# A routing stage whose rstd moves from Pool to ACT, with statistics ten steps ahead and the fill ahead of x

## The diff under test

In the first routing stage rstd is no longer computed on Pool by `pow`. DVE computes the aggregate, the negated mean and the variance plus eps (`dve_moments`), ACT computes `exp(-0.5 * ln(v))` one step later (`act_rstd`), and DVE the factors another step later (`dve_factors`). The statistics stand ten steps ahead instead of four, and ACT's loop begins at step -10. The rings of the factors hold four batches instead of three, in both routing stages. Pool zeroes the fill's source and then only scatters. On the queue of x, quarters 4 to 7 each follow four fills, and quarters 8 to 11 follow all fills; before, quarters 4 to 7 preceded the fills and 8 to 11 stood among the first eight.

```diff
--- before.py
+++ after.py
@@ -37,7 +37,7 @@
 RW = H + 4
 
 BIG = 3 << 20
-XR = 3
+XR, RR = 3, 4
 NQ4 = NT // 4
 
 
@@ -177,8 +177,8 @@
                 gt = CH * max(hi - lo for lo, hi in groups)
                 self.bs = s([P, 2, gt, 6])
                 self.mv = s([P, 2, gt, 2])
-                self.rb, self.nb, self.ve, self.mn = (s([P, XR, TB]) for _ in range(4))
-                self.s1, self.s2 = s([P, XR, TB]), s([P, XR, TB])
+                self.rb, self.nb, self.ve, self.mn = (s([P, RR, TB]) for _ in range(4))
+                self.s1, self.s2 = s([P, RR, TB]), s([P, RR, TB])
                 self.xn = s([P, XR, TB, RW], F32, "xn")
                 self.xt = s([P, 2, HC, 2 * CH, P])
                 self.lt = s([P, 2, P])
@@ -193,8 +193,12 @@
                 self.stats = count(f"{tag}_stats")
                 self.rdone = count(f"{tag}_rstd", 2)
                 self.scaled = count(f"{tag}_scaled")
-                self.normed = count(f"{tag}_normed", 2 * NC + 1)
-                self.based = count(f"{tag}_based", 2 * NC + 1)
+                self.aggregated = count(f"{tag}_moments")
+                self.logged = count(f"{tag}_variance_log")
+                self.powered = count(f"{tag}_power")
+                self.ln = s([P, gt])
+                self.normed = count(f"{tag}_normed", 3 * NC + 1)
+                self.based = count(f"{tag}_based", 3 * NC + 1)
                 self.turned = count(f"{tag}_turned")
                 self.evac = count(f"{tag}_evac", 2)
                 self.raw = count(f"{tag}_raw_logits", 2)
@@ -207,7 +211,7 @@
                 self.cnt = count(f"{tag}_count")
                 self.cread = count(f"{tag}_count_read")
                 self.carried = count(f"{tag}_carried")
-                self.ready = count(f"{tag}_slots", 3)
+                self.ready = count(f"{tag}_slots", 4)
                 self.total = sem(f"{tag}_total")
                 self.scattered = [sem(f"{tag}_scattered{k}") for k in range(XR)]
                 self.pool_links = Links(sem(f"{tag}_pool"))
@@ -239,12 +243,12 @@
 
             def pool_rstd(self, pool, g):
                 lo, hi = self.groups[g]
-                t, r, n = lo // NC, lo // NC % XR, CH * (hi - lo)
+                t, r, n = lo // NC, lo // NC % RR, CH * (hi - lo)
                 k = slice(CH * lo % TB, CH * lo % TB + n)
                 if lo % NC == 0:
-                    pool.wait_ge(self.ready.sem, self.ready.at(min(t - 2, BATCH - 2)))
-                    pool.wait_ge(self.normed.sem, self.normed.at(NC * (t - 2)))
-                    pool.wait_ge(self.based.sem, self.based.at(NC * (t - 2)))
+                    pool.wait_ge(self.ready.sem, self.ready.at(min(t - 3, BATCH - 2)))
+                    pool.wait_ge(self.normed.sem, self.normed.at(NC * (t - 3)))
+                    pool.wait_ge(self.based.sem, self.based.at(NC * (t - 3)))
                 pool.wait_ge(self.stats.sem, self.stats.at(g + 1))
                 apart(pool)
                 links = self.pool_links
@@ -265,6 +269,48 @@
                 nc.gpsimd.tensor_scalar(self.s2[:, r, k], self.nb[:, r, k], 0.5, None,
                                         ALU.mult).then_inc(self.scaled.sem, 1)
 
+            def dve_moments(self, dve, g):
+                lo, hi = self.groups[g]
+                r, n = lo // NC % RR, CH * (hi - lo)
+                k = slice(CH * lo % TB, CH * lo % TB + n)
+                dve.wait_ge(self.stats_in.sem, self.stats_in.at(hi))
+                apart(dve)
+                for i in range(n):
+                    ins = dve.bn_aggr(self.mv[:, g % 2, i, :], self.bs[:, g % 2, i, :])
+                ins.then_inc(self.aggregated.sem, 1)
+                dve.wait_ge(self.aggregated.sem, self.aggregated.at(g + 1))
+                dve.tensor_scalar(self.mn[:, r, k], self.mv[:, g % 2, 0:n, 0], -1.0, None, ALU.mult)
+                dve.tensor_scalar(self.ve[:, r, k], self.mv[:, g % 2, 0:n, 1], EPS, None,
+                                  ALU.add).then_inc(self.stats.sem, 1)
+
+            def act_rstd(self, act, g):
+                lo, hi = self.groups[g]
+                t, r, n = lo // NC, lo // NC % RR, CH * (hi - lo)
+                k = slice(CH * lo % TB, CH * lo % TB + n)
+                if lo % NC == 0:
+                    act.wait_ge(self.ready.sem, self.ready.at(min(t - 3, BATCH - 2)))
+                act.wait_ge(self.stats.sem, self.stats.at(g + 1))
+                apart(act)
+                act.activation(self.ln[:, 0:n], self.ve[:, r, k], ACT.Ln).then_inc(self.logged.sem, 1)
+                act.wait_ge(self.logged.sem, self.logged.at(g + 1))
+                act.activation(self.rb[:, r, k], self.ln[:, 0:n], ACT.Exp, scale=-0.5).then_inc(self.powered.sem, 1)
+
+            def dve_factors(self, dve, g):
+                lo, hi = self.groups[g]
+                t, r, n = lo // NC, lo // NC % RR, CH * (hi - lo)
+                k = slice(CH * lo % TB, CH * lo % TB + n)
+                if lo % NC == 0:
+                    dve.wait_ge(self.normed.sem, self.normed.at(NC * (t - 3)))
+                    dve.wait_ge(self.based.sem, self.based.at(NC * (t - 3)))
+                dve.wait_ge(self.powered.sem, self.powered.at(g + 1))
+                apart(dve)
+                dve.tensor_tensor(self.nb[:, r, k], self.mn[:, r, k], self.rb[:, r, k],
+                                  ALU.mult).then_inc(self.rdone.sem, 1)
+                dve.tensor_scalar(self.s1[:, r, k], self.rb[:, r, k], 0.5, 1.0, ALU.mult, ALU.add)
+                dve.wait_ge(self.rdone.sem, self.rdone.at(g + 1))
+                dve.tensor_scalar(self.s2[:, r, k], self.nb[:, r, k], 0.5, None,
+                                  ALU.mult).then_inc(self.scaled.sem, 1)
+
             def pool_base(self, pool, n):
                 t = n // NC
                 pool.wait_ge(self.normed.sem, self.normed.at(n + 1))
@@ -273,7 +319,7 @@
                 for j in range(CH):
                     k = CH * n % TB + j
                     x_t = self.stream.tile(CH * n + j)
-                    ins = nc.gpsimd.tensor_scalar(x_t, x_t, self.s1[:, t % XR, k:k + 1], self.s2[:, t % XR, k:k + 1],
+                    ins = nc.gpsimd.tensor_scalar(x_t, x_t, self.s1[:, t % RR, k:k + 1], self.s2[:, t % RR, k:k + 1],
                                                   ALU.mult, ALU.add)
                 ins.then_inc(self.based.sem, 1)
 
@@ -306,7 +352,7 @@
                 for j in range(CH):
                     k = CH * n % TB + j
                     ins = act.activation(self.xn[:, t % XR, k, 0:H], self.stream.tile(CH * n + j), ACT.Identity,
-                                         bias=self.nb[:, t % XR, k:k + 1], scale=self.rb[:, t % XR, k:k + 1])
+                                         bias=self.nb[:, t % RR, k:k + 1], scale=self.rb[:, t % RR, k:k + 1])
                 ins.then_inc(self.normed.sem, 1)
 
             def act_evac(self, act, n):
@@ -330,8 +376,8 @@
                 for j in range(CH):
                     k = CH * n % TB + j
                     x_t = self.stream.tile(CH * n + j)
-                    ins = act.activation(x_t, x_t, ACT.Identity, bias=self.s2[:, t % XR, k:k + 1],
-                                         scale=self.s1[:, t % XR, k:k + 1])
+                    ins = act.activation(x_t, x_t, ACT.Identity, bias=self.s2[:, t % RR, k:k + 1],
+                                         scale=self.s1[:, t % RR, k:k + 1])
                 ins.then_inc(self.based.sem, 1)
 
             def act_exp(self, act, c):
@@ -424,8 +470,8 @@
                     dve.wait_ge(links.sem, links.next())
                     dve.tensor_tensor(oh, mid(REV, n), last(rr, E), ALU.is_equal).then_inc(self.ohd.sem, 1)
                 if step == 2:
-                    dve.tensor_tensor(std, self.ve[:, t % XR, tiles], self.rb[:, t % XR, tiles], ALU.mult)
-                    dve.tensor_scalar(row[:, :, R_B], self.mn[:, t % XR, tiles], -1.0, None, ALU.mult)
+                    dve.tensor_tensor(std, self.ve[:, t % RR, tiles], self.rb[:, t % RR, tiles], ALU.mult)
+                    dve.tensor_scalar(row[:, :, R_B], self.mn[:, t % RR, tiles], -1.0, None, ALU.mult)
                     dve.tensor_copy(row[:, :, R_ID].bitcast(U32), TOK[:, TB * t + lo:TB * t + hi])
                     dve.wait_ge(self.expd.sem, self.expd.at(c + 1))
                     dve.reduce_sum(se, d, AX).then_inc(links.sem, 1)
@@ -477,7 +523,7 @@
                     w = 2 if t in (0, BATCH - 1) else 4
                     groups += [(NC * t + lo, NC * t + lo + w) for lo in range(0, NC, w)]
                 tail = Tail(st, "p1", (0, 1), (2, 3), 4, 6, 7, groups, stream, slots1)
-                LEAD, POST, SCATTER, BASE = 4, 11, 15, 3
+                LEAD, POST, SCATTER, BASE = 10, 11, 15, 3
                 s_const = sem("const_in")
                 s_w = sem("w_in")
                 s_prep, s_prepd = sem("prep"), sem("prep_done")
@@ -497,13 +543,13 @@
```

(31 more changed lines are left out.)

## The computation

```python
def _layernorm(x, axis=-1, eps=1e-05):
    m = jnp.mean(x, axis=axis, keepdims=True)
    v = jnp.var(x, axis=axis, keepdims=True)
    return (x - m) / jnp.sqrt(v + eps)

def _L0_ffn_ref(x, w_router, w_gate, w_up, w_down):
    B, S, H = x.shape                       # 8, 2048, 256
    E = w_gate.shape[0]                     # 32
    T = B * S
    C = int(math.ceil(CAPACITY_FACTOR * T / E))
    xt = x.reshape(T, H)
    logits = xt @ w_router
    probs = jax.nn.softmax(logits, axis=-1)
    top1 = jnp.argmax(probs, axis=-1)
    gate = jnp.take_along_axis(probs, top1[:, None], axis=1)[:, 0]
    onehot = jax.nn.one_hot(top1, E, dtype=jnp.int32)
    pos = jnp.cumsum(onehot, axis=0)[jnp.arange(T), top1] - 1
    accepted = pos < C
    slot = jnp.where(accepted, top1 * C + pos, E * C)
    buf = jnp.zeros((E * C + 1, H), dtype=x.dtype).at[slot].set(xt)
    buf = buf[:E * C].reshape(E, C, H)
    g = jnp.einsum('ech,ehf->ecf', buf, w_gate)
    u = jnp.einsum('ech,ehf->ecf', buf, w_up)
    y = jnp.einsum('ecf,efh->ech', jax.nn.silu(g) * u, w_down)
    out_tok = y.reshape(E * C, H)[jnp.clip(slot, 0, E * C - 1)]
    out_tok = jnp.where(accepted[:, None], out_tok * gate[:, None], 0.0)
    return (xt + out_tok).reshape(B, S, H)

x = x + 0.5 * _L0_ffn_ref(_layernorm(x), w_router, w_gate, w_up, w_down)   # the first layer
x = x + _L0_attn_ref(_layernorm(x), ...)     # projections, softplus, a running sum over the sequence
x = x + 0.5 * _L0_ffn_ref(_layernorm(x), w_router, w_gate, w_up, w_down)   # the last layer
```

## Where the time went without the edit

| what | us |
|---|---|
| median of 3 runs | 1800.17 |
| lowest, highest | 1797.11, 1800.28 |
| the profiled execution | 1800.48, span 1798.7 |
| PE busy | 1418.3 (79%) |
| DVE busy | 1154.4 (64%) |
| ACT busy | 1138.9 (63%) |
| POOL busy | 840.7 (47%) |
| POOL `slots<-xn,r` x256, both routings | 258.6, mean 1010 ns |

### Its profile

One profiled execution on the slowest core, in us unless ns is written; L12 is line 12 of the kernel. 1 busy time (PEld: TensorE's weight loads), 2 busy tenths in 40 slices (PEclk: granted clock), 3 DMA queues, 4 the chain that ended last, 5 costly groups with the idle time before them and its releaser, 6 DMA issues. The chain is left out here.

```text
span 1798.7 us, 33096 instructions
## 1 busy us (share of the span) xinstructions
PE 1418.3 (79%) x10906; PEld 1310.0 (73%) x10918; DVE 1154.4 (64%) x3045; ACT 1138.9 (63%) x2392; POOL 840.7 (47%) x1149
## 2 busy tenths in 40 slices
PE   4444530798998998849999999999618998998996
PEld 2222320788888898839999999998518888888886
DVE  3433532567667677637788888878627667667674
ACT  5656741566666666528888778877416666666664
POOL 3267775133433343323437767666752433333343
PEclk8666755899999999969999999999859999999998
DMA  9986542565655655340122322211124333443441
GB/s 364 374 269 208 178 140 91 192 202 182 202 202 178 204 199 189 132 159 1 60 71 88 93 85 75 86 52 51 52 66 122 114 113 115 126 123 107 139 126 33
DMA packets 196857, 250.12 MB, mean 139 GB/s; under 512 B 24618, under 2 KB 181976, under 8 KB 192592
## 3 DMA queue, kind: packets, MB, share of 16 engines
q1 hardware_dynamic: 169040, 204.23, 35.1%
q0 software_dynamic: 27648, 43.78, 7.0%
HBM read 128.05 MB, written 152.17 MB: 156 GB/s over the span
## 5 line engine op out<-in xcount | busy, mean ns | idle before, releaser
L838 PE MATMUL ps<-xs,ws 128*128 128x320 f32 x3072 | 472.9, 312 | 0.0
L838 PEld LDWEIGHTS ps<-xs,ws 128*128 128x128 f32 x3072 | 455.7, 189 | 8.2 <-issue 3.9
L838 PE MATMUL ps<-ws,hs 128*128 128x256 f32 x1920 | 277.5, 292 | 78.7 <-DVE hs L761 69.1
L286 POOL DMA_INDIRECT slots<-xn,r x256 | 258.6, 1010 | 132.2 <-issue 107.0
L838 PEld LDWEIGHTS ps<-ws,hs 128*128 128x128 f32 x1920 | 242.5, 191 | 103.9 <-DVE hs L761 81.5
L673 POOL DMA_INDIRECT x_rows<-ys,oidx x160 | 160.6, 1004 | 293.9 <-DVE ys L782 254.5
L673 POOL DMA_INDIRECT out<-ys,oidx x160 | 160.2, 1001 | 294.0 <-DVE ys L782 254.8
L796 DVE TENSOR_TENSOR hf<-ps,sg 128x320 f32<-128x320 f32 x256 | 125.3, 489 | 241.3 <-ACT sg L726 141.6
L352 PE MATMUL ps<-cf,xn 128*128 128x128 f32 x512 | 100.9, 332 | 144.5 <-ACT xn L308 108.4
L726 ACT ACTIVATE sg<-ps 128x320 f32<-128x320 f32 x256 | 111.7, 436 | 148.3 <-remote 88.5
L308 ACT ACTIVATE xn<-x,r 128x256 f32<-128x256 f32 x256 | 139.1, 593 | 93.7 <-POOL r L260 47.4
(11 more groups left out here) (111 smaller groups left out, 2470.4 us busy)
## 6 DMA issues: line engine op xcount, KB each, us to landing
slots<-zero SPq DMA_DIRECT2D x32, 1300.0 KB, 21.5
xg<-slots SPq DMA_DIRECT2D x64, 650.0 KB
x<-in_x SPq DMA_DIRECT2D x32, 512.0 KB, 9.6
x_rows<-x SPq DMA_DIRECT2D x32, 512.0 KB
wraw<-in_w_gate SPq DMA_DIRECT2D x64, 256.0 KB
wraw<-in_w_up SPq DMA_DIRECT2D x64, 256.0 KB
wraw<-in_w_down SPq DMA_DIRECT2D x64, 256.0 KB
x<-x_rows SPq DMA_DIRECT2D x32, 512.0 KB, 4.8
```

The costliest lines, as they stand in the source:

```text
L286: nc.gpsimd.indirect_dma_start(out=self.slots, out_offset=bass.IndirectOffsetOnAxis(ap=self.slot[:, t % XR, k:k + 1], axis=0), in_=self.xn ...
L838: ins = pe.matmul(dst, left(a, k), right(b, k), start=(n == 0), stop=(n == len(terms) - 1))
```

## Forecast, written ahead of the run

Pool was taken to pace the first routing stage; a first scatter at 110 us, seven batches of 24 us and two half batches with their chain end scatters about 17 us earlier, giving 1783 us, range 1763 to 1801.

## Measured

Slower: a run takes 3.8% more time than it did.

The changed kernel takes 1867.78 us (median of 8 runs, 1864.94 to 1872.69) against 1799.75 us before (median of 8 runs too): ratio 1.0382, 95% interval 1.0369 to 1.0394, slower by 68 us. All of it lies in the first routing: the table load with which ACT enters the experts comes at 387.34 instead of 316.83 us, 70.5 us later, and from there to the end of the span it is 1482 us in both.

What follows compares the result with a forecast made beforehand.

Steps and rivals of the forecast that it cites:

- Pool paces the stage: First routing stage: 16 scatters and two rstd groups take about 27.9 us a batch on Pool; without rstd 20.4 us.
- A batch takes 23 to 24.5 us: First routing: ACT's 20.4 us plus new activations, softmax's Exp and statistics waits; gives back 3.5 to 5 us a batch.
- The head: Before the first scatter: later x loads delay ACT's start, moving the first scatter from 78 to about 105 to 110 us.
- The sum: First routing: scatters end near 295 to 300 us instead of 312.5, about 17 us less in all.
- The rival: First routing: unbroken scatters stall PE and DVE every batch, late head isn't made up; about 1812 us; slower given 0.13.

## Review

### Why the prediction was wrong

The main cause of the loss: freed of the rstd, Pool scatters 16 tiles in one run of 20.1 us, and the semaphore updates of PE that fall due from about 9 us into the run come only 1 to 3 us after its last scatter. In six such runs ACT stands 12 to 14 us, 77 us in all, at its copy of the raw logits (PE's result of the router matmuls), while PE and DVE have next to nothing to do. With idle work of 1.7 us put on Pool after every four scatters, that wait was gone (0.4 us at most) and the kernel took 1811.5 us instead of 1867.8: 56 us of the 68, although Pool had four idle operations per batch more. The second cause is the head, the time up to the first scatter, where ACT stands 20.0 and 23.8 us at Ln for statistics of tiles whose loads now stand between the fills: with the old order of fills and loads alone, the changed kernel took 1841.2 us, 27 us less. The two overlap with Pool's limits and don't add: with the old order and breaks of 3.3 us after every eight scatters it took 1802.7 us, 65 us less.

Point by point:

- **Pool paces the stage, at 27.9 us a batch before, and loses 7.4 us of it.** Half right. Pool's work per batch fell from 27.9 to 20.4 us. But most batches of before took longer than Pool's work: the first scatters of the first two were 28.1 us apart, those of the next four 36.6, 29.4, 29.8 and 30.4 us.
- **A batch takes 23 to 24.5 us after the change.** This is the step that failed. From first scatter to first scatter were 39.7 us on the average over three batches (149.31 to 268.29 us). Of these, ACT's eight steps at 2.55 us are 20.4, the wait of Ln for statistics that now stand behind the choice's chain on DVE is 4.7 on the average, Ln and Exp are 0.7 for two groups, the softmax's Exp is 0.5, and the stall at the copy of the raw logits is 12.9: together 39.2. All but the stall make 26.3 us, 2 more than forecast; the stall wasn't in the sum at all. Seven batches were to give back 25 to 35 us; from the first scatter to the end of the last the stage took 272.3 us instead of 234.6, 37.7 us more.
- **The head: the first scatter moves from 78 to 105 to 110 us.** Right but for 1 us: Ln for the first group of batch 1 ran at 43.8 us (forecast 41), that of the next at 72.3 us (70), and the first scatter came at 110.8 us, where it had come at 77.9.
- **The sum: 17 us less.** The forecast's own two terms, 25 to 35 us given back and 27 to 32 us lost at the head, come to about nothing. The 17 us came from setting batches of 24 us, laid end to end, against an end of scatters that had been measured, so they hung on the step that failed: the scatters were to end at 295 to 300 us and ended at 383.1 (312.5 before). Even without the stall, with a break after every four scatters, a batch took 27.3 us.
- **The rival: scatters without a break hold up PE and DVE in every batch, and the kernel takes about 1812 us.** It was the right mechanism, read from a copy that had stood 20.6 us late in the one long run of scatters, and it was priced too low, 56 us under what the kernel took. The trace of before would have given more. In its run of 26 scatters (245.95 to 278.99 us) PE's matmuls for that copy end by their row at 256.38, 10.4 us into the run, and the copy began 3.9 us after the last scatter, at 282.93. By this one case, an estimate for a run of 16, which lasts 20.1 us, is that the result comes 13.6 us late. Over six runs that is near 80 us; the forecast of 1812 us left 12 for stalls, head and gain together.

The matmul row of that case, and two copies of ACT after runs of eight scatters with rstd behind them, all in the kernel before (a late copy has "remote" as its releaser):

```profile
255.30 1.08 PE L361 MATMUL ps<-r,wr 128*32 128x128 f32 x16 [3.04 <-issue]
...
95.96 0.59 ACT L316 COPY r<-ps 128x512 f32<-128x512 f32 x1 [5.82 <-remote]
...
160.27 0.59 ACT L316 COPY r<-ps 128x512 f32<-128x512 f32 x1 [1.27 <-remote]
```

After its runs of eight, before showed such waits of 0.4 to 5.8 us. The rstd that the change took from Pool as dead weight, 3.2 us and a gap of 0.6 behind every eight scatters, had been such a break. That it was this break that had let PE's results through is argued from the runs with idle work in its place; the changed kernel with the rstd put back on Pool wasn't run.

That long runs of scatters make the stalls is shown, by breaks of 1.7 us after four scatters and of 3.3 us after eight that end or shorten them, and by one of 0.26 us after eight that hardly helps (1863.7 us). It isn't the fetch of PE's instructions, which the breaks leave as it is, nor bandwidth: the DMA's share was 0.52 during a stall, from 199.20 to 212.50 us.

Not every engine's update comes late: in the run of 26 scatters ACT's update of 262.36 us stands at the end of its copy (262.35), while PE's of the matmuls above came at 282.91. The end of a run isn't the only thing that frees PE's updates either: in that same run two of PE came at 254.64 and 261.74 us, 5.0 and 9.5 us behind their rows' ends, and with the break of 0.26 us four stalls of five ended before the run's last scatter did. Nor is it parted whether Pool's work on the scatters or their transfers do it: the update of 212.56 us came 2.7 us behind the last scatter's bar and 1.4 us behind the last landing recorded of that run (211.19 us).

What in the chip holds the updates back is open. So is the shortest break that suffices: after eight scatters 0.26 us is too short and 3.3 us leaves 1.6 to 3.0 us of wait at this copy, and the run with 1.7 us changed both the break and the number of scatters. The changed kernel with breaks after four and the old order together wasn't run; from 1811.5 us and the 22 us that the old order was worth with breaks after eight, an estimate is about 1790 us.

### What to carry to other kernels

Where Pool issues indirect transfers and other engines wait for PE's results, long unbroken runs of them are suspect: before taking other work off Pool, ask whether it was the break between them. In this kernel a break of 1.7 us after every four was enough for ACT. A wait on a single core that the profile calls "remote", and that ends just behind a run on another engine, is to be priced by where in that run it began and multiplied by how often the change will make such runs. And statistics further ahead ask for their data earlier: an order of loads that cost 3 us with statistics four steps ahead cost 27 us in the changed kernel, where they stand ten steps ahead.

### What the runs showed of the hardware

- In a run of scatters at 1.28 us each, the profile's rows have PE's matmuls end on time, and their semaphore updates came 12 to 14 us behind those ends, three within 0.1 us. With a break of 3.3 us after every eight, ACT's copy that needs them began 1.6 us after the first run's last scatter; with 1.7 us after every four, it waited no longer than 0.4 us.
- An operation of 0.26 us on Pool between runs of eight left stalls of 8.3 to 12.2 us; a change of operation alone doesn't let the updates go at once.
- ACT's updates were not late where PE's were: in a run of 26 scatters one of ACT stands at 262.36 us, at the end of its copy (262.35), while one of PE, for matmuls whose row ends at 256.38 us, came at 282.91 us.
- A scatter's bar on Pool (0.97 us) isn't its transfer. The Trainium skill (Perfetto Trace Analysis, DMA Instruction — SWDGE (GPSIMD)) says that it ends when the last descriptor is written, not when the data have moved. The trace agrees: the scatter of 208.85 us has a bar to 209.82, and landings of that batch's scatters are recorded until 211.19 us.
